# A fused attention and FFN block on one core: another prologue, weight maxima by TensorE, and u turned in four blocks

## The chip, the cores and the metric

One core of a Trainium2 chip runs the whole program in one launch. The metric is the device time of that launch in microseconds: the median of several runs for a verdict, and one profiled execution for all rows of the trace. TensorE is called PE in the rows, VectorE DVE, ScalarE ACT, GpSimd POOL and SyncE SP; PEld is TensorE's weight load.

## The reference, cut to what matters

```python
mod = (silu(c) @ w_mod).reshape(B, 6, 1, -1)           # c: (2, 512), w_mod: (512, 3072)
sa, ca, ga, sb, cb, gb = (mod[:, n] for n in range(6))
ga = sign(ga) * max(abs(ga), 0.25)                      # the same for gb
h = layernorm(x) * (1 + ca) + sa                        # x: (2, 4096, 512)
u = h / norm(h) * 512 ** 0.5 * gamma
q, kv, a = split(u @ W_qkva.T, 3)                       # W_qkva: (1536, 512)
y = scan(y = sigmoid(a) * y + kv) along the sequence
x = x + ga * q * y
h = fp4(layernorm(x) * (1 + cb) + sb)                   # blocks of 16, FP4 grid times a scale
z = fp4(silu(h @ fp4(w_gate).T) * (h @ fp4(w_up).T))    # w_gate, w_up: (1408, 512)
x = x + gb * (z @ fp4(w_down).T)                        # w_down: (512, 1408)
```

All of it is f32. The kernel reaches f32 accuracy with f16 products by splitting each operand into a high and a low half, scaled by a power of two that comes from the largest absolute value of the weight. So a maximum over all 128 partitions of each weight stands ahead of its split.

## The kernel before, in words

The 8192 rows of x are worked in 16 groups of 512 (`NGA`), eight per batch, for the attention, and then in 64 tiles of 128 for the FFN. Every engine has its own instruction stream, written out by hand in the order in which it runs; semaphores tie the streams together. There is no planner.

**Prologue.** SP loads c, gamma, two of six parts of `w_mod` (lines 334 to 338), all of `W_qkva` (line 339), the first x group (340) and a third part. TensorE makes the first two modulation rows, `one_ca` and `sa` (`modulation`, line 858), on two partitions; VectorE copies them (`copy_row`, 1038), and SP writes them to DRAM and reads them back spread over all partitions (lines 245 and 248). TensorE turns `W_qkva` into 12 tiles (871) through four banks; ScalarE writes the high half `wq_hi` (721), VectorE the low half `wq_lo` (1080). The maximum of `W_qkva` is a reduction on VectorE (1059) followed by an all-reduce over partitions on GpSimd (517). TensorE then makes `ga` (879) and the three FFN rows `one_cb`, `sbb`, `gb` (858), all ahead of the first group. The last of these rows gets the 0.25 floor (`keep_away`, 1046 to 1049).

**u of a group.** `stats` and `mean_var` on VectorE (1020, 1025); `adaln` on GpSimd: four small ops (523 to 529), then for each of four blocks of 128 rows a multiplication with `one_ca` (535) and an addition of `sa` (537), fed by ScalarE's `apply` (678) and followed by its `squares` (685); five small ops give `rnorm` (540 to 546). ScalarE writes the high half `u_hi` (692), VectorE the low half `u_lo` (1031). SP then turns all of u with one DMA (`turn_u`, 358):

```python
sp.wait_ge(u_lo_ready, NJ * (i + 1))
wait(sp, q_ready, CH * (i - 1))
sp.dma_start(uT[p].rearrange("p h j k t -> p (h j k) t"), u_half.rearrange("p h j d -> p (h j d)"),
             transpose=True).then_inc(uT_loaded[p], 16)
```

**Products of a group.** For each of four column blocks m TensorE makes a, kv and q (`product`, 892), 12 matmuls of 512 columns each; ScalarE makes the decays (698), VectorE scans and multiplies (`mix`, 1140 and 1146). `product_a` waits for the mix two blocks earlier, and `turn_mix` of the group before (917) stands after m = 0 and inside m = 1. VectorE adds x (`add_x`, 1155), SP stores the result.

**FFN weights beside the groups.** VectorE takes the four maxima of the raw weights (`weight_max`, 1092) in group 0, between its mixes; SP had loaded them (365). A second all-reduce on GpSimd (577) and `weight_scales` on VectorE follow. Then each of groups 0 to 14 quantises one weight tile (11 of gate and up, 4 of down): `w_normalise` (1167 to 1175), `w_steps` on ScalarE (706), `w_round` (1183, 1186), GpSimd's `w_scales` and `w_dequantise` (560, 567), `w_hi` (712), `w_lo` (1192), and SP turns the halves (431). `W_TIMES` and, for groups 0 to 2, the later `W_LATE` say after which m each step stands. GpSimd does `adaln` of the next group ahead of the weight tile.

Of the kernel before, what the change touches and what calls it, by code (L numbers as in the profile page):

```python
# [34 lines left out]
ALU = mybir.AluOpType  # L35
ACT = mybir.ActivationFunctionType
AX = mybir.AxisListType
# [21 lines left out]
def adaln_block_kernel(nc, x, w_qkva, gamma, w_gate, w_up, w_down, c, w_mod, out):  # L59
# [17 lines left out]
    mod_dram = nc.dram_tensor("modulation_scratch", (5, B, D), F32, kind="Internal").ap()  # L77
# [5 lines left out]
    with ExitStack() as ctx:  # L83
# [42 lines left out]
        LEAD = 3  # L126

# [5 lines left out]
        def groups(eng, body):  # L133

            for b in range(B):
                for g in range(LEAD):
                    body(b * NG + g, g % 2, b, g == 0, False, "gate, up")  # L140
                middle = "down" if b == B - 1 else "gate, up"
                with eng.Fori(b * NG + LEAD, b * NG + NG - 3, 2) as i:
                    body(i, 1, b, False, False, middle)
                    body(i + 1, 0, b, False, False, middle)
                for g in range(NG - 3, NG):
                    body(b * NG + g, g % 2, b, False, g == NG - 1,
                         None if b == B - 1 and g == NG - 1 else middle)
# [20 lines left out]
        wq_nat = view(NQ * D).rearrange("p (n k) -> p n k", n=NQ)  # L168
        ga_size = view(CH * B).rearrange("p (c b) -> p c b", b=B)
        used[0] = 0  # L170
        uT = [None, None]
        uT[1] = view(KD * GT).bitcast(F16).rearrange("p (h j k t) -> p h j k t", h=2, j=NJ, k=KD)
        mixT = [view(CH * GT).rearrange("p (c t) -> p c t", c=CH) for _ in range(2)]
        xr = view(NJ * D).rearrange("p (j d) -> p j d", j=NJ)
# [3 lines left out]
        w_s = view(NBF)  # L178
        w_r = view(NBF)
        decay = [view(GT) for _ in range(2)]  # L180
# [3 lines left out]
        u_half = view(NJ * D).bitcast(F16).rearrange("p (h j d) -> p h j d", h=2, j=NJ)  # L184
        uT[0] = view(KD * GT).bitcast(F16).rearrange("p (h j k t) -> p h j k t", h=2, j=NJ, k=KD)
# [5 lines left out]
        raw_down = [t[:, :].bitcast(F32) for t in wd_flat]  # L191

# [7 lines left out]
        c_loaded, wq_loaded = sem("c_loaded"), sem("wq_loaded")  # L200
# [3 lines left out]
        mix_rows_kept, ffn_rows_kept = sem("mix_rows_kept"), sem("ffn_rows_kept")  # L204
        mix_rows_loaded, ffn_rows_loaded = sem("mix_rows_loaded"), sem("ffn_rows_loaded")
# [31 lines left out]
        ROWS = ((1, one_ca, 1.0), (0, sa, 0.0), (4, one_cb, 1.0), (3, sbb, 0.0), (5, gb, 0.0))  # L237
        NROW, NMIX = len(ROWS), 2

        def mod_row(part):  # L240

            return wmod[0:B, part, 0, :]
# [6 lines left out]


        assert KF == (B - 1) * NG + LEAD and CH == NG - LEAD - 1
        W_TURNS = 4

        W_TIMES = (-1, 0, 0, 2, 2)
        W_LATE = {0: (2, 3, 3, 3, 3), 1: (1, 2, 2, 3, 3), 2: (0, 1, 1, 2, 2)}

        def w_turns(i, kind):  # L260

            if kind == "gate, up":
                return [(w_half[:, half, w * D:(w + 1) * D], dst[:, :, bass.ds(i * P + w * F, P)])
                        for half, dst in enumerate((wgu_hi, wgu_lo)) for w in range(2)]
            return [(w_half[:, half, k0 * P:k1 * P], dst[:, k0:k1, bass.ds((i - KF) * P, P)])
                    for half, dst in enumerate((wd_hi, wd_lo)) for k0, k1 in ((0, KF // 2), (KF // 2, KF))]

        def w_width(kind):
            return 2 * D if kind == "gate, up" else F

# [25 lines left out]
        used[0] = 4 * NJ * D  # L296
# [34 lines left out]
        with nc.Block() as block:  # L331
            @block.sync
            def _(sp):
                sp.dma_start(vec_rows[0:B * KD, :], c.rearrange("b (k p) -> (b k) p", p=P)).then_inc(c_loaded, 16)
                sp.dma_start(vec_rows[B * KD:NV, :], gamma.rearrange("(k p) -> k p", p=P)).then_inc(c_loaded, 16)
                w_mod_part = w_mod.rearrange("(k p) (n m) -> n p k m", p=P, n=6)
                for part in (1, 0):
# [3 lines left out]
                sp.dma_start(wmod[:, 2], w_mod_part[2]).then_inc(wmod_loaded[2], 16)  # L341
                for n in range(NMIX):
                    sp.wait_ge(row_ready, n + 1)
                    keep_row(sp, n, mix_rows_kept)
                sp.wait_ge(mix_rows_kept, 16 * NMIX)
                for n in range(NMIX):
                    spread_row(sp, n, mix_rows_loaded)
                for part in (4, 3, 5):
                    sp.dma_start(wmod[:, part], w_mod_part[part]).then_inc(wmod_loaded[part], 16)
# [3 lines left out]

                def turn_u(i, p):
# [9 lines left out]
                def load_maximum(raw, src, w):  # L364
                    sp.dma_start(raw.rearrange("p (n k) -> p n k", k=src.shape[1]),
                                 src.rearrange("(n p) k -> p n k", p=P)).then_inc(raw_loaded[w], 16)
# [1140 lines left out]
```

## Time and profile before

| | |
|---|---|
| median of 3 runs | 2003.8 us (2003.11 to 2004.44) |
| the profiled execution | 2004.49 us; its span 2002.4 us |
| mean granted clock of TensorE | 0.987 of full |
| busy share of the span | PE 97%, PEld 47%, DVE 85%, ACT 31%, POOL 61% |
| DMA | 219.27 MB, mean 110 GB/s |

The span goes from the first to the last instruction. A busy share is an average over stages; a matmul's end is modelled. A wait is put down to the semaphore that came last.

### The profile page before, as it was taken

The page shows a single profiled execution, that of the slowest core. Times are in us where ns is not written, and L with a number is a line of the kernel's source. Part 1 is how long each engine was busy: PE and PEld are TensorE (multiplying, and loading weights), DVE is VectorE, ACT ScalarE, POOL GpSimd, SP SyncE. Part 2 cuts the span into 40 slices and gives each one's busy share as a digit, 9 for nine tenths or more (in the row PEclk, how much of TensorE's full clock was granted, in tenths as well). Part 3 has the DMA queues.
Part 4 walks back from the last instruction along what each step waited for, and adds up shares of the span by engine and source line. Part 5 has one row for each costly group of instructions (what it writes and reads, how often), then busy time and mean ns, then how long its engine had stood idle before and what let it go on. Part 6 is the DMA issues. An engine that isn't in the chain of part 4 may idle for free.

```text
span 2002.4 us, 27116 instructions
## 1 busy us (share of the span) xinstructions
PE 1940.2 (97%) x9401; PEld 931.3 (47%) x9401; DVE 1709.6 (85%) x2089; ACT 628.3 (31%) x880; POOL 1213.2 (61%) x1082
## 2 busy tenths in 40 slices
PE   4979999999999999999999999999999999999998
PEld 2334444444444444444444444444444444444443
DVE  4677878787878999999999999999999999999985
ACT  2223343433332333233233233323322322332321
POOL 2346464646444676676676676676676676776731
PEclk7989999999999999999999999999999999999999
DMA  6846656575743433433433433433433333333333
GB/s 248 290 118 160 174 150 168 149 176 150 177 102 104 95 74 72 102 73 74 103 71 76 100 71 79 99 72 81 97 71 83 94 71 85 92 71 86 85 64 73
DMA packets 417964, 219.27 MB, mean 110 GB/s; under 512 B 356310, under 2 KB 356322, under 8 KB 417900
## 3 DMA queue, kind: packets, MB, share of 16 engines
q1 hardware_dynamic: 417900, 218.44, 43.9%
q8 instruction: 38, 0.62, 0.1%
q14 instruction: 26, 0.21, 0.0%
HBM read 96.48 MB, written 33.57 MB: 65 GB/s over the span
## 4 chain that ended last, share of the span: by engine, by line
PE 85%; DVE 6%; DMA 3%; issue 2%; POOL 2%; ACT 1%; SPq 0%; DVEq 0%; POOLq 0%; ACTq 0%
PE bank L945 42%; PE bank L966 21%; PE bank L892 19%; DMA arena<-arena 3%; PE bank L917 1%; DMA arena<-in_L_attn_W_qkva_dram 1%; DVE arena L1031 1%; PE bank L858 1%; POOL arena L537 1%; POOL arena L535 1%; DVE small L1092 0%; DVE bn L1020 0%; DVE arena L1140 0%; PE bank L978 0%; DVE arena L1302 0%
## 5 line engine op out<-in xcount | busy, mean ns | idle before, releaser
L945 PE MATMUL bank<-wgu_hi,arena 128*128 128x512 f16 (+1 forms) x3072 | 869.3, 361 | 2.0 <-DVE arena L1249 2.0
L945 PE MATMUL bank<-wgu_lo,arena 128*128 128x512 f16 (+1 forms) x1536 | 555.0, 361 | 0.0
L892 PE MATMUL bank<-arena,wq_hi 128*128 128x512 f16 x1536 | 459.8, 381 | 17.9 <-DMA arena<-arena 9.0
L945 PEld LDWEIGHTS bank<-wgu_hi,arena 128*128 128x128 f16 x3072 | 300.6, 98 | 309.9 <-issue 2.3
L966 PE MATMUL bank<-wd_hi,arena 128*128 128x512 f16 x1386 | 422.3, 379 | 4.2 <-DMA arena<-arena 4.2
L892 PE MATMUL bank<-arena,wq_lo 128*128 128x512 f16 x768 | 292.4, 381 | 0.0
L966 PE MATMUL bank<-wd_lo,arena 128*128 128x512 f16 x693 | 262.6, 379 | 0.0
L892 PEld LDWEIGHTS bank<-arena,wq_hi 128*128 128x128 f16 x1536 | 150.1, 98 | 196.8 <-issue 14.7
L945 PEld LDWEIGHTS bank<-wgu_lo,arena 128*128 128x128 f16 x1536 | 150.3, 98 | 153.7
L966 PEld LDWEIGHTS bank<-wd_hi,arena 128*128 128x128 f16 x1386 | 135.6, 98 | 168.4 <-DMA arena<-arena 2.9
L1249 DVE SCALAR_TENSOR_TENSOR arena<-bank,small,arena 128x512 f32<-128x512 f32 (+1 forms) x192 | 134.1, 699 | 91.7 <-PE bank L945 85.7
L632 POOL TENSOR_TENSOR arena<-arena 128x512 f32<-128x512 f32 x63 | 153.1, 2431 | 92.5 <-DVE arena L1323 92.5
L590 POOL TENSOR_TENSOR arena<-arena,ln_eps 128x1 f32<-128x1 f32 x64 | 12.1, 190 | 302.3 <-DVE arena L1202 302.3
L740 ACT ACTIVATE arena<-arena 128x512 bf16<-128x512 f32 x64 | 40.3, 630 | 420.2 <-DVE arena L1224 420.2
L601 POOL TENSOR_TENSOR arena<-arena,one_cb 128x512 f32<-128x512 f32 x64 | 163.1, 2548 | 4.6 <-ACT arena L733 4.6
L1309 DVE TENSOR_TENSOR arena<-arena 128x1408 f32<-128x1408 f32 (+1 forms) x65 | 160.0, 2463 | 2.2
L603 POOL TENSOR_TENSOR arena<-arena,sbb 128x512 f32<-128x512 f32 x64 | 156.3, 2443 | 5.0
L754 ACT ACTIVATE arena<-bank,small 128x512 f32<-128x512 f32 (+1 forms) x192 | 122.6, 640 | 115.7 <-PE bank L945 115.7
L761 ACT ACTIVATE arena<-arena 128x1408 f16<-128x1408 f32 (+1 forms) x65 | 88.2, 1359 | 220.8 <-DVE arena L1309 220.8
L1302 DVE SCALAR_TENSOR_TENSOR arena<-arena 128x1408 f32<-128x1408 bf16 (+1 forms) x65 | 142.7, 2195 | 0.1
L1140 DVE TENSOR_TENSOR_SCAN arena<-arena,bank 128x512 f32<-128x512 f32 x64 | 81.0, 1266 | 66.7 <-ACT arena L698 50.5
L892 PEld LDWEIGHTS bank<-arena,wq_lo 128*128 128x128 f16 x768 | 75.4, 98 | 91.7 <-issue 1.9
(136 smaller groups left out, 2653.1 us busy)
## 6 DMA issues: line engine op xcount, KB each, us to landing
arena<-in_L_attn_x_dram SPq DMA_DIRECT2D x32, 1024.0 KB, 5.4
arena<-x_scratch SPq DMA_DIRECT2D x128, 256.0 KB, 3.1
x_scratch<-arena SPq DMA_DIRECT2D x16, 1024.0 KB, 4.4
out_dram<-arena SPq DMA_DIRECT2D x64, 256.0 KB, 3.1
arena<-in_L_wmod_dram SPq DMA_DIRECT2D x6, 1024.0 KB, 8.7
arena<-in_L_attn_W_qkva_dram SPq DMA_DIRECT2D x1, 3072.0 KB, 15.2
wgu_hi<-in_L_ffn_w_gate_dram SPq DMA_DIRECT2D x1, 2816.0 KB, 13.4
wgu_lo<-in_L_ffn_w_up_dram SPq DMA_DIRECT2D x1, 2816.0 KB, 10.4
```

Source lines behind the costliest of these rows:

```text
L601: pool.tensor_tensor(xn[p], xn[p], one_cb[:, b, :], ALU.mult).then_inc(f_cb_ready, 1)
L603: pool.tensor_tensor(xn[p], xn[p], sbb[:, b, :], ALU.add).then_inc(f_adaln_ready, 1)
L632: pool.tensor_tensor(gated[p], gated[p], x_res[p], ALU.add).then_inc(x2_ready, 1)
L754: act.activation(h[p][:, at:at + w], g_bank[n][:, 0:w], ACT.Silu, scale=col("gate_scale", B)[:, b:b + 1]).then_inc(silu_gate_ready, 1)
L761: act.activation(h_half[p][:, 0, cut], h[p][:, cut], ACT.Copy).then_inc(h_hi_ready, 1)
L892: last = pe.matmul(dst[m % 2][:, :].rearrange("p (j t) -> p j t", j=NJ), w[:, k, at], uT[p][:, half, :, k, :], start=(n == 0), stop=(n == ...
L945: last = pe.matmul(dst[n][:, 0:w], xT[p][:, half, k, :], wt[:, k, cut], start=(m == 0), stop=(m == 3 * KD - 1))
L966: last = pe.matmul(d_bank[p][:, :], hT[p][:, half, k, :], wt[:, k, :], start=(m == 0), stop=(m == 3 * KF - 1))
L1140: dve.tensor_tensor_scan(state[m], decay[m % 2], kv_bank[m % 2][:, :], 0.0 if first else state[m][:, GT - 1:GT], ALU.mult, ALU.add).then_i ...
L1249: dve.scalar_tensor_tensor(h[p][:, at:at + w], up_bank[n][:, 0:w], col("up_scale", B)[:, b:b + 1], h[p][:, at:at + w], ALU.mult, ALU.mult) ...
L1302: dve.scalar_tensor_tensor(h[p][:, cut], step_h[:, cut], MAGIC, t_h[:, cut], ALU.max, ALU.subtract).then_inc(hq_grid_ready, 1)
L1309: dve.tensor_tensor(blocks(h[p][:, cut]), blocks(h[p][:, cut]), sn_h[p][:, nb].unsqueeze(2).broadcast_to([P, nb.stop - nb.start, BLOCK]), ...
```

## The change

The maxima over partitions leave GpSimd: TensorE turns the column of partial maxima to rows, VectorE reduces each row and puts the results on a diagonal, and a product with ones spreads them to all partitions. `one_ca` and `sa` are made on all partitions at once, by a product with silu(c) repeated along the columns (`silu_wide`), and copied out by ScalarE; their DRAM trip goes. x is loaded first. For group 0 the multiplication and addition of `adaln` are split: GpSimd does blocks 0 and 2, VectorE blocks 1 and 3. `W_qkva` is loaded in three parts (a, kv, q) and turned in that order through seven banks: seven tiles ahead of `ga`, three between `ga` and the first product, two behind it; the first product needs only the first four split. The FFN rows move from the prologue into group 0, after a of m = 2, and their DRAM trip behind the turns of group 1. The raw weights (2816, 2816, 1408 and 1408 KB) are loaded by ScalarE's queue. The maxima of the raw weights are spread over groups 0 and 1, the weight tiles move one group later, and group 3 takes two. u is turned in four blocks, each as soon as its `u_lo` is done; products still wait for all four. The loops over groups, of one pass each, are written out.

```diff
+                sp.dma_start(xs[0], x_group[0]).then_inc(xs_loaded[0], 16)
                 for part in (1, 0):
-                    sp.dma_start(wmod[:, part], w_mod_part[part]).then_inc(wmod_loaded[part], 16)
-                sp.dma_start(wq_nat, w_qkva.rearrange("(n p) k -> p n k", p=P)).then_inc(wq_loaded, 16)
-                sp.dma_start(xs[0], x_group[0]).then_inc(xs_loaded[0], 16)
...
+                    load_modulation(part)
+                for part in (2, 1, 0):
+                    sp.dma_start(wq_nat[part], w_qkva_part[part]).then_inc(wq_loaded[part], 16)
+                load_modulation(2)
...
+                def turn_u(i, p):
                     wait(sp, q_ready, CH * (i - 1))
+                    for j in range(NJ):
+                        sp.wait_ge(u_lo_ready, NJ * i + j + 1)
+                        sp.dma_start(uT[p][:, :, j].rearrange("p h k t -> p (h k) t"),
+                                     u_half[:, :, j, :].rearrange("p h d -> p (h d)"),
+                                     transpose=True).then_inc(uT_loaded[p], 16)
...
+        GROUP_WEIGHTS = {0: (), 1: (0,), 2: (1,), 3: (2, 3), NGA - 1: ()}
+        W_TIMES = {0: (1, 1, 2, 3, 3), 1: (0, 1, 1, 2, 2), 2: (-1, 0, 0, 1, 1), 3: (2, 3, 3, 3, 3),
+                   4: (1, 2, 2, 3, 3), 5: (0, 1, 1, 2, 2)}
@@ gpsimd, adaln @@
+                    if i == 0:
+                        pool.wait_ge(mix_row_copied, 2)
+                    for n, j in enumerate((0, 2) if i == 0 else range(NJ)):
...
-                pool.wait_ge(max_ready, 2)
-                pool.partition_all_reduce(col("q_max", 2), col("q_part", 2), P,
-                                          bass.bass_isa.ReduceOp.max).then_inc(max_all, 1)
@@ scalar @@
+                apply(0, 0)
+                for n in (0, 2, 1, 3):
+                    copy_mix_row(n)
+                squares(0, 0)
+                u_hi(0, 0)
...
+                load_maximum(raw_gate, w_gate, 0)
+                decays(0, 0)
+                load_maximum(raw_up, w_up, 1)
+                for half, raw in enumerate(raw_down):
+                    load_maximum(raw, w_down[half * D // 2:(half + 1) * D // 2], 2)
@@ tensor @@
+                for n, (part, b) in enumerate(((1, 0), (1, 1), (0, 0), (0, 1))):
+                    mix_row(n, part, b)
+                for n in range(4):
+                    turn_wq(n)
+                pe.wait_ge(mix_row_copied, 4)
+                for n in range(4, 7):
+                    turn_wq(n)
+                turn_maximum(bank[3], col("part_max", 4), max_ready, max_turned)
+                spread_maximum(bank[3], col("top_diagonal", 4)[0:4, :], max_diagonal, max_all)
                 pe.wait_ge(wmod_loaded[2], 16)
+                pe.wait_ge(max_copied, 1)
...
+                for n in range(7, 10):
+                    turn_wq(n)
...
+                    if i == 0:
+                        pe.wait_ge(wq_split, KD)
+                        product_a(0, 0, 0)
+                        for n in range(10, NWQ):
+                            turn_wq(n)
...
+                        product_a(0, 0, 2)
+                        for n in range(NROW):
+                            ffn_row(n)
...
+                        if i == 1 and m == 2:
+                            pe.wait_ge(x1_ready, NJ)
+                            turn_maximum(t_bank[0], col("part_max", 4), wmax_ready, wmax_turned)
                         product_q(i, p, m)
+                        if i == 1 and m == 2:
+                            spread_maximum(t_bank[0], col("top_diagonal", 4)[0:4, :], wmax_diagonal, wmax_all)
@@ vector @@
+                def diagonal(space, turned, ready):
+                    dve.wait_ge(turned, 1)
+                    then(dve.tensor_reduce(col("top_row")[0:4, :], space[0:4, 0:P], AX.X, ALU.max))
+                    dve.tensor_scalar(col("top_diagonal", 4)[0:4, :], ident[0:4, 0:4], col("top_row")[0:4, :], None,
+                                      ALU.mult).then_inc(ready, 1)
...
+                dve.wait_ge(mix_row_copied, 2)
+                for n, j in enumerate((1, 3)):
+                    dve.tensor_tensor(u[:, j, :], u[:, j, :], one_ca[:, 0, :], ALU.mult).then_inc(ca0_ready, 1)
+                    dve.tensor_tensor(u[:, j, :], u[:, j, :], sa[:, 0, :], ALU.add).then_inc(h0_ready, 1)
+                for n, part in enumerate((2, 1, 0)):
+                    dve.tensor_reduce(col("part_max", 4)[:, n:n + 1], wq_nat[part], AX.XY, ALU.max,
+                                      apply_absolute_value=True).then_inc(max_ready, 1)
+                diagonal(bank[3], max_turned, max_diagonal)
+                u_lo(0, 0, (0, 1))
+                dve.wait_ge(max_all, 1)
+                dve.tensor_copy(col("top_max", 4), bank[3][:, P:P + 4]).then_inc(max_copied, 1)
...
+                    if i == 0:
+                        mix(0, 0, 0, 0, True)
+                        mix(0, 0, 0, 1, True)
+                        for n in range(NROW):
+                            copy_row(n)
+                        weight_max(0, raw_gate)
+                        u_lo(1, 1)
+                        mix(0, 0, 0, 2, True)
+                        weight_max(1, raw_up)
+                        stats(2, 0)
+                        mix(0, 0, 0, 3, True)
+                        mean_var(2, 0)
+                        return
```

In group 1 VectorE's order is: mix of m = 0, half of `add_x`, the two maxima of `w_down`, the other half, mix of m = 1, `u_lo` of group 2, `w_normalise` of the first weight tile, `diagonal`, mix of m = 2, `weight_scales`.

## Rows read from the trace of the kernel before

**Rows 1.** Who TensorE waited for in the whole run: total, times, longest.
```profile
PE bank L892 <- DMA arena<-arena: 9.0, 6, 3.5
PE bank L892 <- DVE arena L1146: 8.1, 2, 7.3
```
**Rows 2.** Chain that ended last, in order of time: start, length, what.
```profile
28.67 7.34 issue
...
138.54 8.17 DMA arena<-arena
...
146.76 9.61 PE bank L892 x36
...
163.30 25.90 PE bank L892 x120
```
**Rows 3.** Timeline of TensorE, prologue: start, length of the whole piece, instructions, idle before.
```profile
7.01 8.61 PE L858 MATMUL bank<-arena,silu_c 128*2 128x512 f32 x16 [3.96 <-DMA arena<-in_L_wmod_dram]
...
29.35 3.67 PE L871 MATMUL bank<-ident,arena 128*128 128x128 f32 x16 [9.63 <-DVE wq_lo L1080]
...
45.73 6.83 PE L879 MATMUL bank<-silu_c,arena 128*128 128x2 f32 x32
...
66.50 0.59 PE L892 MATMUL bank<-arena,wq_hi 128*128 128x512 f16 x2 [0.82 <-issue]
```
**Rows 4.** Timeline of VectorE, prologue and group 0.
```profile
15.66 0.68 DVE L1038 TENSOR_SCALAR arena<-bank 2x512 f32<-2x512 f32 x1 [2.75 <-PE bank L858]
17.73 6.55 DVE L1059 TENSOR_REDUCE small<-arena 128x1 f32<-128x6144 f32 x1 [1.39 <-DMA arena<-in_L_attn_W_qkva_dram]
...
88.29 6.01 DVE L1092 TENSOR_REDUCE small<-wgu_lo 128x1 f32<-128x5632 f32 x1
94.22 2.73 DVE L1031 SCALAR_TENSOR_TENSOR arena<-arena,rnorm 128x512 f16<-128x512 f32 x4
```
**Rows 5.** Windows: keep-away row, statistics with mean, mix, a restart of TensorE, normalising.
```profile
core 0: us, PE busy (x) PEld busy (x) DVE busy (x) ACT busy (x) POOL busy (x), PEclk, DMA share, GB/s
65.72:68.75 3.03, 2.25 (x11) 1.10 (x12) 2.87 (x5) 0.00 (x0) 0.00 (x0) 1.00 0.00 0
68.88:71.77 2.89, 2.89 (x15) 1.36 (x14) 2.85 (x8) 1.97 (x2) 0.00 (x0) 1.00 0.49 100
102.85:104.86 2.01, 0.00 (x0) 0.00 (x0) 1.97 (x4) 0.00 (x0) 0.39 (x1) 0.50 0.15 28
105.00:109.00 4.00, 4.00 (x10) 1.43 (x11) 3.79 (x9) 0.04 (x1) 0.00 (x0) 0.50 0.00 0
138.37:141.68 3.31, 3.31 (x17) 1.53 (x16) 3.21 (x6) 0.00 (x0) 1.19 (x1) 1.00 0.92 286
```
**Rows 6.** Timeline of GpSimd, u of group 1.
```profile
71.85 0.20 POOL L523 TENSOR_TENSOR rstd<-mv,ln_eps 128x4 f32<-128x4 f32 x1 [19.53 <-DVE mv L1025]
...
74.64 1.28 POOL L535 TENSOR_TENSOR arena<-arena,one_ca 128x512 f32<-128x512 f32 x1 [0.93 <-ACT arena L678]
```
**Rows 7.** Timeline of ScalarE, u_hi of group 1.
```profile
88.06 2.56 ACT L692 ACTIVATE arena<-arena,rnorm 128x512 f16<-128x512 f32 x4 [1.72 <-POOL rnorm L546]
```
**Rows 8.** Timeline of GpSimd, group 11.
```profile
454.95 2.65 POOL L535 TENSOR_TENSOR arena<-arena,one_ca 128x512 f32<-128x512 f32 x1
```
**Rows 9.** Timeline of VectorE, group 11: w_round beside that op, first u_lo.
```profile
456.50 2.57 DVE L1186 SCALAR_TENSOR_TENSOR arena<-arena 128x1408 f32<-128x1408 bf16 x1
...
466.59 2.79 DVE L1031 SCALAR_TENSOR_TENSOR arena<-arena,rnorm 128x512 f16<-128x512 f32 x1 [0.37 <-ACT arena L692]
```
**Rows 10.** Line 438, the turn of an FFN tile (a quarter of u's size).
```profile
L438 SPq DMA_TRANSPOSE arena<-arena x64: 1231/1232/1260, 608.9 to 1934.5; - x64
...
DMA to landing us min/median/max: 3.0/3.1/3.9
```
**Rows 11.** Line 358, the turn of u: issue in ns, then landing.
```profile
L358 SPq DMA_TRANSPOSE arena<-arena x16: 4778/4830/6652, 57.0 to 574.6; - x16
...
DMA to landing us min/median/max: 6.7/6.7/8.2
```
**Rows 12.** Timeline of SP: an issue with many loads outstanding.
```profile
78.77 5.74 SPq L423 DMA_DIRECT2D arena<-in_L_attn_x_dram  x1
```

More of the change, by code:

```diff
@@ L131, in wait, with groups @@
                 eng.wait_ge(s, value)
-        def groups(eng, body):
+        def groups(body):
             for b in range(B):
[L139 to L147, printed above, removed]
+                for g in range(NG):
+                    body(b * NG + g, g % 2, b, g == 0, g == NG - 1)
         def tiles(eng, body):
@@ L480, in slot @@
                         load_residual(i + 1, 1 - p)
-                groups(sp, group)
+                groups(group)
                 turn_x(0, 0)
@@ L767, in steps_of_h, with group @@
                     act.activation(step_h[:, cut], h[p][:, cut], ACT.Abs, scale=TO_STEP).then_inc(hq_step_ready, 1)
-                def group(i, p, b, first, last, kind):
-                    more = not (b == B - 1 and last)
-                    step_at, hi_at = W_LATE.get(i, W_TIMES)[1::2] if isinstance(i, int) else W_TIMES[1::2]
+                def group(i, p, b, first, last):
+                    more = i < NGA - 1
                     def weights(at):
-                        if kind and at == step_at:
-                            w_steps(i, kind)
-                        if kind and at == hi_at:
-                            w_hi(i, kind)
+                        for w in weights_of(i):
+                            if at == times_of(w)[1]:
+                                w_steps(w)
+                            if at == times_of(w)[3]:
+                                w_hi(w)
+                    if i == 0:
+                        apply(1, 1)
+                        decays(0, 1)
+                        squares(1, 1)
+                        decays(0, 2)
+                        u_hi(1, 1)
+                        decays(0, 3)
+                        return
                     decays(i, 0)
@@ L850, in _, with mix_row @@
                 pe.transpose(bank[3][:, 0:NV], vec_rows[:, :], ident[0:NV, 0:NV]).then_inc(vec_turned, 1)
-                def modulation(n):
+                def mix_row(n, part, b):
+                    pe.wait_ge(wmod_loaded[part], 16)
+                    for k in range(KD):
+                        last = pe.matmul(bank[n][:, :], silu_wide[:, b, k, :], wmod_part(part)[:, k, :],
+                                         start=(k == 0), stop=(k == KD - 1))
+                    last.then_inc(mix_row_ready, 1)
@@ L860, in modulation, with turn_wq @@
                     last.then_inc(mod_ready, 1)
-                pe.wait_ge(silu_ready, 1)
-                for n in range(NMIX):
-                    modulation(n)
-                pe.wait_ge(wq_loaded, 16)
-                for n in range(KD * 3):
-                    k, part = n // 3, n % 3
-                    if n >= 4:
-                        pe.wait_ge(wq_split, n - 3)
+                def turn_wq(n):
+                    part, k = WQ_TILES[n]
+                    pe.wait_ge(wq_loaded[part], 16)
+                    wait(pe, wq_split, WQ_AFTER[n])
@@ L1382, in group @@
                     weights(3)
-                groups(dve, group)
+                groups(group)
                 dve.wait_ge(wT_loaded, 16 * W_TURNS * (NGA - 1))
```

449 lines of the change are left out of this document (241 added, 208 removed).

## The prediction

> **What bounds the kernel now.** I read the waits of TensorE first, because it is the engine that hardly rests. In the whole run its long-lived product lines wait in two places only: 9.0 us in six waits for a turned u (DMA, L892; the longest 3.5) and 8.1 us in two waits for VectorE's mix (the longest 7.3) [rows 1]. So past the prologue nearly every microsecond is TensorE's own, and one saved before group 2 comes off the end. The chain that ended last says the same: before group 2 it runs through VectorE, GpSimd, DMA and an "issue" stretch of 7.34 us behind GpSimd's first all-reduce; from 146.76 it is 120 matmuls in 25.90 us, 0.216 each, group after group [rows 2]. TensorE's timeline shows what it does before: modulation rows at 7.01, turned tiles, ga, and only at 66.50 the first product [rows 3].
>
> Group 2 is my mark. It begins at 146.76, and its first 36 matmuls take 9.61 us where 36 at 0.216 are 7.78: the clock had fallen [rows 2]. Its effective start is 146.76 + 1.83 = 148.6. I work out the same moment for the changed kernel.
>
> **The timetable after the change.** Each step starts with the last of what it needs.
>
> *Loads.* The first 1 MiB part of w_mod lands at 7.01 [rows 3], the W_qkva load four MiB later at 17.73 [rows 4]: 2.68 us per MiB. Now x comes first: x at 7.0, part 1 at 9.7, part 0 at 12.4. LayerNorm of x is done while the rows are made, and costs nothing; with 8 us of slack it would also hide a 7.34 us issue gap like that of [rows 2].
>
> *Two rows on all partitions.* Four f32 products instead of two. The two of before end 15.66 − 7.01 = 8.65 us after they begin; the second takes 2.75 + 0.68 = 3.43 [rows 3, 4], so the first takes 5.2, at half clock for a while. Now 9.7 + 5.2, then three times 3.43: 14.9, 18.4, 21.8, 25.2. GpSimd waits for the first and third copies: 21.8 + 0.7 (as VectorE's 0.68 copy) = 22.5. The two DRAM trips of these rows go.
>
> *u of group 0.* Scale and shift are split: GpSimd two blocks (four ops of 1.28 [rows 6]), VectorE two (four of about 0.68, as u_lo: 2.73 for four [rows 4]). Side by side that would be over at 25.2 on VectorE and 27.7 on GpSimd. But a GpSimd op of this kind took 2.65 next to a VectorE op with two SBUF inputs, and VectorE's took 2.57 [rows 8, 9]; 2.65 is 1.28 plus a wait. So they take turns: 4 × 1.28 + 4 × 0.68 = 7.8, both free at about 30.3. I take this end.
>
> *Maxima of W_qkva.* VectorE begins them only then: the 6.55 us reduction, now in three parts [rows 4]: 36.9. Turn, diagonal and spread are four hops, each put at 0.2 as the smallest GpSimd op [rows 6]; they replace the all-reduce: 37.6 with waits. Meanwhile u_hi is ready (the tail from the last add to u_hi is 88.06 − 74.64 − 8 × 1.29 = 3.1 [rows 6, 7]: 33.4). Two u_lo (1.4) and a copy: 39.2. Behind this copy TensorE's queue holds ga's 32 small matmuls (6.83 us) and three tiles (0.92 each at half clock [rows 3]): 39.2 + 6.8 + 2.8 = 48.8. The scale chain, the first four weight splits (about 44.7) and the turned u (about 45.2) are earlier. Group 0 starts at 48.8, against 66.50.
>
> *Group 0.* Before the FFN rows stand 84 matmuls (18.1), two tiles (1.0) and the cold start: a restart after an idle stretch ran at 0.50 clock from 105 to 109 [rows 5], so 1.9 is lost. 48.8 + 21.0 = 69.8. Three rows at 3.43: 80.1. Their cover is gone, but they were ahead of group 0 before, so this moves and does not add. VectorE then does in order: last row with keep-away 3.0 [rows 5], first weight maximum 6.0, u_lo of group 1 2.7 [rows 4], mix 2.0 [rows 5], second maximum 6.0, statistics of group 2 2.5, mix 2.0, mean 0.3: 104.6. Nothing hides these 24.5 us: TensorE only needs u_lo out of them for group 1, but group 2 hangs on the last.
>
> *Group 1.* From the mean to u_hi took 88.06 − 71.85 = 16.2 [rows 6, 7]; u_lo 3.4 more: 124.2. VectorE's queue then has the first weight tile's normalising, 3.3 [rows 5], ahead of the diagonal for the weight maxima, and **TensorE waits for that diagonal** between m = 2 and m = 3: 124.2 + 3.3 + 0.7 = 128.2. This is the wait that the change adds; queued behind it are the last 36 matmuls of group 1. TensorE itself would be there at about 123.8: u_lo of group 1 ends at 91.8, its blocks land by 96.6, 108 matmuls take 23.3, two turns of mix about 2, the restart 1.9. So it stands 4.4 us, then 7.8 + 1.9: group 2 at 137.9. GpSimd's second all-reduce and its gap are gone, but behind this queue they bring nothing.
>
> Gain at group 2: 148.6 − 137.9 = **10.7 us**.
>
> *u in four blocks.* A block of a quarter is the transfer that x has later: issue 1.23, landing 3.1 [rows 10]; the whole u needs 4.83 to issue and 6.7 to land [rows 11]. Ready blocks come 0.68 apart, issues 1.23, so the last lands 3 × 1.23 + 3.1 = 6.8 after the first u_lo, 4.75 after the last: 1.9 earlier than now. In the last four groups the first u_lo took 2.79 next to GpSimd, so there too the other three follow close behind it [rows 9]. The waits there are 9.0 − 3.5 = 5.5 us in five [rows 1]. VectorE and GpSimd, not the transfer, set their pace, so the lead counts once: **1.9 us**, ends 0 and 5.5. SP's queue holds the turns no longer than before (4 × 1.23 against 4.83), and the weight loads behind them go out no later. In group 0 the FFN rows' DRAM trip, the first weight loads and the x tile to be added move behind the turns of group 1, to about 94 to 100; VectorE adds that tile near 107 and has until about 117, when the second mix is due, so some us of lateness are covered there.
>
> *Weights a group later.* Two tiles fall in group 3, with the late times that groups 0 to 2 had. By [rows 5] a tile's normalising is 3.3 us of VectorE, and the quarter blocks give 1.9 us back; I take 0, ends 0 and 3. Unrolled loops keep the same bodies: 0.
>
> **Sum.** The profiled execution took 2004.5 us, its span of 2002.4 and 2.1 around it: 2004.5 − 10.7 − 1.9 = 1991.9, predicted 1992. The median of the runs, 2003.8, is 0.7 lower; I make no use of that. Unknown prices: without the turn-taking of VectorE and GpSimd −5.1; no clock loss at the added wait −1.9; late groups −3.6 or +1.9; two tiles in group 3 up to +3.
>
> **Rivals.** *A shorter VectorE chain.* If the diagonal is there when TensorE comes, the 4.4 us and its restart of 1.9 go: 1985.6. For it: 4.4 us is the difference of two long sums. Against: the order on VectorE is fixed, with 24.5 us ahead of group 2's u.
>
> *ScalarE held by its loads.* The raw weights, 8.25 MiB, are now issued by ScalarE; with many loads outstanding one issue held SP for 5.74 us [rows 12]. Three stand right behind the first decay, ahead of group 1's LayerNorm and the second decay; VectorE's copies of the FFN rows come behind that decay's mix, and the third row needs the first copied. Free at about 55 + 17 = 72, ScalarE gives the second decay near 76, the copy near 79, and the third row, due at 76.7, starts 2.4 us late: 1994.3, with a slower queue 1998. Against: SP's own loads are nearly through by then.
>
> *The gain is not passed on.* One more GpSimd gap of 7.34 us [rows 2] behind group 0's cover, in the chain to group 2's u, gives 1999.2; with 3 us for the two tiles 2002, no change. Against: GpSimd keeps no all-reduce, and its LayerNorm at 71.85 started on VectorE's word, with no such gap [rows 6].
>
> *Slower: blocks that land one after another.* If a block starts when the one before has landed, four need 12.4 us, 10.3 after the last u_lo instead of 6.7. That is 3.6 us in each of 14 groups, 51; less an estimated 1 to 2 us of slack in the nine that do not wait now: 2004.5 − 10.7 + 37 = 2031. It decides from about 8 us after the last u_lo. Against it: landing minus issue is 1.9 us for a quarter and for the whole [rows 10, 11], so a transfer flows while it is issued.
>
> The Trainium skill speaks for this rival: "DMA: Bandwidth & Descriptors", section "Anatomy of one DMA — SWDGE (gpsimd) path", gives each DMA about 2.0 us of fixed cost, measured on GpSimd's queue, and its section "Bandwidth" wants them batched to 1 MiB; paid in series, three more blocks would be 6 us a group. The 1.9 us above agrees with its fixed part; whether it is paid in series no row here shows.
>
> **How the numbers follow.** Forecast 0.60, shorter chain 0.17, held ScalarE 0.11, not passed on 0.08, slower 0.04. A measurement here can tell about 0.2%, 4 us. Faster: the first three, 0.88; same 0.08; slower 0.04. The range reaches from the forecast with the −5.1, −1.9 and some of the late groups, 1982, to the held ScalarE with 3 us for the late groups and some of the gap, 2000.
>
> **What would show it.** In the profile after: the first product near 49, with ga and three tiles just ahead; stretched GpSimd adds near 22 to 30; a TensorE wait on VectorE late in group 1, near 125 to 128, and group 2 near 138; no all-reduce and no issue gap; transposes of 1.23 us in fours; smaller DMA waits from 444 on, earlier by 11. A first product before 45, or no wait in group 1, would put the time below the forecast; ScalarE idle behind its own issues, or block landings above 6 us, above it.

## The result and the profile after

The changed kernel takes 2000.56 us in the median of 20 runs (1997.79 to 2003.29) against 2003.39 of the kernel before in 20 runs beside it: a ratio of 0.9986, 95% interval 0.998 to 0.9993. The gain is about 2.8 us where 12 were forecast. The profiled execution took 2000.1 us, its span 1998.3; the two profiled spans differ by 4.1 us, and the marks below add up to that and not to the 2.8 of the medians.

The timeline of TensorE after (start, length of the whole piece, instructions, idle before) answers to [rows 3]:

```profile
35.34 0.37 PE L904 MATMUL bank<-ident,small 128*4 128x128 f32 x1 [6.56 <-DVE small L1152]
...
37.82 6.96 PE L926 MATMUL bank<-silu_c,arena 128*128 128x2 f32 x32 [0.89 <-DVE small L1157]
44.64 1.09 PE L897 MATMUL bank<-ident,wd_lo 128*128 128x128 f32 x4
45.52 1.91 PE L897 MATMUL bank<-ident,wd_hi 128*128 128x128 f32 x8
47.23 0.80 PE L937 MATMUL bank<-arena,wq_hi 128*128 128x512 f16 x2
...
95.55 1.03 PE L937 MATMUL bank<-arena,wq_hi 128*128 128x512 f16 x2 [4.68 <-DMA arena<-arena]
...
126.11 0.58 PE L909 MATMUL bank<-small,vec_rows 4*128 4x4 f32 x2 [3.61 <-DVE small L1092]
```

The prologue does what it was to do: the first product at 47.2 and not at 66.5 (forecast 48.8), ga and three tiles just ahead of it, and near the end of group 1 the new wait for the diagonal, 3.6 us (forecast 4.4). Who TensorE waited for between 30 and 640 (total, times, longest; compare [rows 1]):

```profile
PE bank L937 <- DMA arena<-arena: 9.9, 5, 4.7
PE bank L904 <- DVE small L1152: 6.6, 1, 6.6
PE bank L909 <- DVE small L1092: 4.2, 2, 3.6
PE bank L962 <- DVE arena L1249: 3.1, 1, 3.1
```

The last line is new: a wait for VectorE's addition of x, which before had none over 1.8 us, its one wait of this kind. To see where it stands, I take one mark in each group from TensorE's timelines, the start of the group's first transposes of x1 (it comes 36 matmuls after the group's start):

| mark, us | before | after | gained so far |
|---|---|---|---|
| group 2 | 156.2 | 143.6 | 12.6 |
| group 4 | 222.3 | 209.3 | 13.0 |
| group 5 | 255.2 | 251.7 | 3.5 |
| group 11 | 452.1 | 448.7 | 3.4 |
| FFN, first tile | 619.5 | 613.0 | 6.5 |
| end of span | 2002.4 | 1998.3 | 4.1 |

So 12.6 us were won by group 2, and 9.5 went in one piece between the marks of groups 4 and 5. The windows of groups 2 to 5 of the changed kernel, from the start of each to the start of the next, say it too (columns as in [rows 5]):

```profile
core 0: us, PE busy (x) PEld busy (x) DVE busy (x) ACT busy (x) POOL busy (x), PEclk, DMA share, GB/s
135.97:168.80 32.83, 32.83 (x162) 15.88 (x160) 24.57 (x33) 12.89 (x23) 17.64 (x19) 1.00 0.68 175
168.80:201.60 32.80, 32.80 (x162) 15.92 (x160) 22.68 (x28) 12.69 (x22) 17.76 (x19) 1.00 0.62 169
201.60:242.32 40.72, 34.62 (x161) 16.60 (x159) 28.38 (x39) 13.85 (x23) 19.52 (x21) 0.96 0.56 137
242.32:275.20 32.88, 32.88 (x153) 15.64 (x154) 24.00 (x32) 13.85 (x23) 18.91 (x20) 0.95 0.64 160
```

Group 4 lasts 40.72 us where its neighbours last 32.8, with 6.1 us of idle TensorE, and group 5 begins at a fallen clock (0.95 over the group, 0.55 in its first 3.7 us). VectorE, which does the tile's work, is not full in either group: it rests for 10.1 us in group 3 and for 12.3 in group 4. The chain that ended last, in order of time (start, length, what), shows what group 5 waited for:

```profile
196.08 1.29 SPq L380
...
198.05 3.23 DMA arena<-in_L_ffn_w_up_dram
201.29 1.23 DVE arena L1261
...
204.51 2.47 DVE bn L1099 x4
206.97 1.19 DVE arena L1234
...
209.23 1.12 DVE arena L1277
210.37 1.24 DVE arena L1280
...
211.68 1.94 POOL arena L569
213.61 0.17 POOL rstd L525
...
223.63 8.44 DMA x_scratch<-arena
...
233.88 3.85 SPq L380
...
239.17 3.10 DMA arena<-arena
```

Read downwards: SyncE issues the blocks of u(4), then the load of tile 3, the second tile of group 3; VectorE's normalising (L1261) has been waiting for it, 4.3 us, since SyncE can load tile 3 only when VectorE is done with tile 2. Behind the normalising, in VectorE's order, stand the statistics of group 5 (L1099) and the last mix of group 3 (L1234), whose x additions fall into group 4; then the tile's rounding (L1277, L1280). GpSimd multiplies by the tile's scale (L569) and only then begins the LayerNorm of group 5 (L525). The rest is the ordinary chain to u(5), each piece late, with a store of x1 that lands in 8.4 us (4.3 in the median) and a block that takes 3.85 us to issue. Two ways to u(5) end together: the first `u_lo` is done at 232.06 (VectorE L1110, from 231.37), and at 232.06 the store has landed. SyncE reached that store late too, behind tile 3's four turns, which had waited for VectorE's last step on the tile (L1286, done at 216.0).

Later the blocks do help: the waits at the starts of groups 12 to 15 were 5.2 us in four and are 2.2 in three, 3.0 less. In the FFN 2.4 us are lost again; 1.7 of it is the second down product, 33 matmuls in 8.98 us after and 7.29 before, at a fallen clock (0.81). The FFN's code is the same in both kernels, and this stretch also differs between executions: 1382.9 us before, 1384.2 in `e14_before_narrow`, 1382.5 to 1385.4 in runs of the changed kernel with edits elsewhere; the second down product is short in `e10_narrow` (7.3 us) and long in `e13_store_first` (9.0).

### The profile page after: what moved, and what is told of

It is laid out like the page before. It is cut to its first block, busy times and chain, and to the rows that moved or that the text cites. A ratio compares the mean times of both kernels' runs of the same rounds, so it can differ in the third digit from the quotient of the medians.

```text
span 1998.3 us, 27056 instructions
## 1 busy us (share of the span) xinstructions
PE 1950.1 (98%) x9423; PEld 937.8 (47%) x9423; DVE 1710.9 (86%) x2102; ACT 631.8 (32%) x884; POOL 1206.8 (60%) x1076
## 4 chain that ended last, share of the span: by engine, by line
PE 80%; DVE 8%; POOL 4%; issue 2%; DMA 2%; ACT 2%; SPq 1%; ACTq 1%; DVEq 0%; POOLq 0%
PE bank L1017 42%; PE bank L1038 21%; PE bank L937 15%; POOL arena L537 1%; POOL arena L539 1%; DMA arena<-arena 1%; DVE arena L1110 1%; PE bank L962 1%; SPq L380 1%; ACTq L724 1%; PE bank L878 1%; DVE arena L1234 1%; DVE small L1188 0%; DVE arena L1396 0%; DVE bn L1099 0%
## 5 line engine op out<-in xcount | busy, mean ns | idle before, releaser
L1234 DVE TENSOR_TENSOR_SCAN arena<-arena,bank 128x512 f32<-128x512 f32 x64 | 81.1, 1267 | 78.7 <-ACT arena L707 62.2
```

The costliest lines, as they stand in the source:

```text
L1234: dve.tensor_tensor_scan(state[m], decay[m % 2], kv_bank[m % 2][:, :], 0.0 if first else state[m][:, GT - 1:GT], ALU.mult, ALU.add).then_i ...
```

## The experiments

Theory A: the second tile in group 3 costs what is missing. Theory B: the block transposes do, queued beside loads and stores. Theory C: the FFN takes back whatever is gained early. All edits are against the changed kernel unless said otherwise; ratios are to the kernel before, with 95% intervals. The changed kernel's own is 0.9986 (0.998 to 0.9993). A line of three dots stands for code left out. The expectations put a gate/up tile at 8.6 us of VectorE; by the rows it is 6.8 (3.2 normalising, 2.4 rounding, 1.2 for its low half).

### No pair, u whole, both, the pair in group 14

`e1_single`:

```
-GROUP_WEIGHTS = {0: (), 1: (0,), 2: (1,), 3: (2, 3), NGA - 1: ()}
+GROUP_WEIGHTS = {0: (), **{g: (g - 1,) for g in range(1, NGA - 1)}, NGA - 2: (NGA - 3,), NGA - 1: ()}
...
```

The last down tile is left out, and its columns are zero.

> No group takes two weight tiles: group i takes tile i-1, and the last down tile is left out (its columns are zeroed by GpSimd instead). Theory A (the second tile in group 3 makes the last mix of that group and all behind it late): group 4 takes 32.8 to 33.5 us in place of 40.7, and the time falls by 6 to 8 us against the changed kernel, to about 1993.5. Theory B (the four block transposes of u queue behind a weight load and a store, whichever group has them): group 4 still stands over 3 us above 32.8, time 1997 to 1999. Theory C (whatever is gained early is given back by the FFN stage): about 2000.

Measured: 1990.1 us, 0.9931 (0.9917 to 0.9944). The window from 207 to 250, first of the changed kernel, then of this one:

```profile
207.00:250.00 43.00, 36.89 (x165) 17.31 (x163) 28.76 (x41) 15.34 (x26) 22.09 (x24) 0.92 0.52 132
```
```profile
207.00:250.00 43.00, 43.00 (x213) 21.02 (x212) 33.35 (x39) 18.30 (x33) 26.55 (x28) 1.00 0.53 147
```

TensorE never rests here. Theory A holds and theory C falls: the early gain reaches the end. The price, 10.4 us, is above even A's own 6 to 8, but it holds the work of the tile that is left out.

`e2_whole` makes `turn_u` one DMA that waits for all four blocks, as the kernel before had it (group 0 keeps its four):

```
-for j in range(NJ):
-    sp.wait_ge(u_lo_ready, NJ * i + j + 1)
+sp.wait_ge(u_lo_ready, NJ * (i + 1))
...
```

> From group 1 on u is turned by one DMA of 32 blocks, as before the change; group 0 keeps its four. Theory A: group 4 stays at 39 to 41 us; the issue goes from 5.4 to 4.8 us and the last landing comes about 1.5 to 2 us later, so the three waits of groups 11 to 15 grow by 1 to 2 us each: time 1999 to 2004. Theory B: group 4 falls to 34 to 36 us and the time to about 1995. Theory C: about 2000.

2004.5 us, 1.0005 (0.9996 to 1.0014): 4 us slower than with blocks. Groups 6, 7 and 12 to 15 wait for u, 0.9 to 1.8 us each. Group 4 is as slow as ever, 40.8 us from its start to that of group 5. So theory B, which asked for 34 to 36, falls.

`e3_both`:

```
 the edits of e1_single and e2_whole
```

> The edits of the two kernels above together. Theory A: about 1993.5, within 2 us of the first alone. Theory B: 3 to 6 us below the first alone, since the blocks' price goes too. If four blocks are a gain that the prediction put at 1.9 us of loss: 2 to 4 us above the first alone.

1990.7 us, 0.9936 (0.9923 to 0.995): 0.6 above `e1_single`, which the intervals do not separate. So blocks are worth some 4 us while a pair makes u late, and nothing that can be measured without it.

`e4_late`, against `e1_single`, with the last tile done and the early and late times at the pair:

```
-NGA - 2: (NGA - 3,)
+NGA - 2: (NGA - 3, NGA - 2)
```

> All weight tiles are done; the group with two is group 14 (both down tiles, 1408 columns wide) in place of group 3. Theory A with a price that moves with the pair: group 4 at 33, group 15 some 8 us longer, time about 2000. Theory A with the price only where GpSimd, the store and the load meet in that way: about 1994, at most 2 us above the kernel without the last tile.

2005.4 us, 1.0007 (0.9998 to 1.0016). Group 5 is 8.3 us earlier than in the changed kernel (243.4), and from group 15's mark to the FFN's it takes 43.8 us, not 30.2. The price moves with the pair. It is higher there, 15 us against `e1_single`, but not like for like: the pair is two down tiles, which are wider, and one of them is the tile that `e1_single` leaves out.

### The last tile at the tail, and two waits of the prologue

`e5_tail`:

```
+GROUP_WEIGHTS = {0: (), **{g: (g - 1,) for g in range(1, NGA)}}
...
 weights(3)
+if i == NGA - 2:
+    w_normalise(NW - 1)
```

> All weight tiles are done and no group takes two: group i takes tile i-1, and of the last down tile VectorE's first part and ScalarE's steps stand at the very end of group 14, the rest at the start of group 15. Theory A (the price belongs to two tiles inside one group): about 1991 to 1994, group 4 at 32.8. Rival (the last tile costs its time wherever it stands, as it did in group 14): group 15 and the FFN's start some 6 to 10 us later than in the kernel without it, time 1997 to 2001.

1998.8 us, 0.9976 (0.9965 to 0.9987). Groups 1 to 14 run as without the last tile, then the FFN starts 9.0 us later (614.2 against 605.2): the rival was right. There VectorE prepares the first FFN tiles, and TensorE waits 3.2 us for a mix and 3.3 us for a DMA ahead of the first gate and up products.

`e6_diagonal`:

```
-weights(1)
 if i == 1:
     diagonal(t_bank[0], wmax_turned, wmax_diagonal)
+weights(1)
```

> In group 1 VectorE's diagonal of the weight maxima stands ahead of the first weight tile's normalisation (3.2 us of work) and not behind it. Theory: the wait before the spread falls from 3.6 us to 0.4 or less, the 1.5 us of slower matmuls behind it go, and group 2 begins 3 to 4.5 us earlier; if group 4's end follows, time 1996 to 1997.5. Rival (group 4's end is set by the chain VectorE to GpSimd, which does not begin earlier): group 2 earlier, but group 5 at the same place, time 2000.

2000.1 us, 0.9982 (0.9973 to 0.9992), no change. The 3.6 us wait is gone and group 2's mark stands at 139.4 (143.6), but group 5's at 252.7 (251.7). The rival's outcome holds. The gain of 4.2 us does not last until group 4, though: 2.3 are left at group 3's mark (174.1, was 176.4) and nothing at group 4's (209.8, was 209.3). Groups 3 and 4 now begin with waits for u of 1.2 and 0.8 us, and group 4's first transposes wait 1.7 us for a mix.

`e7_order`:

```
-weight_max(0, raw_gate)
 u_lo(1, 1)
+weight_max(0, raw_gate)
```

> In group 0 VectorE takes the second halves of u(1) (2.7 us) ahead of the first weight maximum (6.0 us). Theory: the transposes of u(1) begin about 4 us earlier and the 4.7 us wait at group 1's start falls to 1 us or none; what is gained there is partly spent at the wait before the spread, since the VectorE chain to u(2) is not shorter: group 2 begins 0 to 2 us earlier, time 1998.5 to 2000.5. Rival (ScalarE, held 10 us by the loads it issues, is what makes u(1) late): the wait stays above 3 us.

2001.9 us, 0.9989 (0.998 to 0.9998). The wait for u(1) is gone, so the rival, ScalarE, is not what made u(1) late. But two waits for mixes (3.5 and 2.3 us) and 6.1 at the spread took its place, and group 2 is 3.5 us later where 0 to 2 earlier was expected.

`e8_three`:

```
 the edits of e5_tail, e6_diagonal and e7_order
```

> The three edits above together. If their gains add: the first one's time less 3 to 6 us, 1985 to 1990. If group 2's earlier start is spent again in the following groups: within 1.5 us of the first one's time.

1998.1 us, 0.9974 (0.9962 to 0.9985): 0.7 below `e5_tail`, which the intervals do not separate. The early gain was small here, 1.4 us at group 2's mark, and 0.2 is left of it at group 4's.

### What in the pair costs

`e10_narrow`:

```
 def w_width(w):
+    if w == 3:
+        return BLOCK
```

> Of the second tile of group 3 all loads, turns, waits and the order stay, but VectorE, ScalarE and GpSimd work on 16 of its 1024 columns, so that its work is all but left out. If the work of the tile on the engines is the price: group 4 at 32.8 to 34, time 1992 to 1994. If the late load (VectorE idle 4.3 us ahead of the normalisation) and the eight transposes in SyncE's queue are: group 4 still 36 to 39 us, time 1996 to 1999.

1991.8 us, 0.994 (0.9925 to 0.9955). The same window:

```profile
207.00:250.00 43.00, 43.00 (x217) 21.52 (x215) 30.39 (x48) 17.97 (x32) 25.74 (x29) 1.00 0.57 148
```

VectorE still waits 4.4 us for the tile's load here, and SyncE still issues the eight transposes of the two tiles, and TensorE does not rest. So it is the engines' work on the tile, and what waits for it: tile 3's turns are out at 214.5 and the store of x1 has landed at 222.9, where the changed kernel has 222.9 and 232.1. The run does not divide the price among the three engines. The early gain reaches the end here too.

`e11_dq_vector` takes two steps of tile 3 from GpSimd; VectorE does both behind its rounding:

```
+if w != 3:
     w_scales(w)
     w_dequantise(w)
...
```

> The second tile stays where it is, but its scale and its multiplication by it (0.2 and 1.9 us on GpSimd) are VectorE's, so that GpSimd's chain to u(5) begins at the mean, not behind the tile. If GpSimd's queue is what carries the delay: u(5)'s chain begins some 4.5 us earlier (2.4 of rounding, 1.9 of its own), group 4 falls to 35 to 37 us, time 1995 to 1997. If the late mix and load stall carry it: group 4 stays above 38, time 1999 to 2001.

1999.1 us, 0.9978 (0.9969 to 0.9988): 1.4 us less, which the intervals do not separate from the changed kernel. GpSimd begins the LayerNorm of group 5 0.1 us after group 4's mark and not 4.3, but the first block of u(5) leaves only 0.8 us earlier, counted from that mark: the store of x1, for which SyncE waits, lands at 232.4. So freeing GpSimd alone does not bring u(5) forward. What GpSimd's share is worth stays open, as VectorE has more to do here.

`e9_across`, with that edit too; times from 4 on lie in the next group:

```
-3: (2, 3, 3, 3, 3)
+3: (3, 3, 4, 5, 5)
...
+if i == 4 and at == -1:
+    w_round(3)
+    w_dequantise(3)
+if i == 4 and at == 0:
+    w_lo(3)
...
+if i == 4:
+    turn_weights(3)
```

> Group 3 still begins two tiles, but of the second one the normalisation stands behind the last mix and the mean of u(5), its rounding at the start of group 4, its two GpSimd steps are done by VectorE, its second halves stand before the second pair of x additions of group 4, and its load and turns move with them. Theory A (the pair costs because it stands ahead of that mix and of GpSimd's chain to u(5), not because of its 8.6 us of VectorE work as such): group 4 falls from 40.7 us to 33 to 36 and the time to 1991 to 1995. Rival (VectorE simply has no room for 8.6 us more in two groups): group 4 and group 5 together stay 6 us or more above 65.6, time 1998 to 2002.

1997.5 us, 0.9969 (0.9957 to 0.9981). The time lies between theory A's and the rival's. From mark to mark group 4 takes 38.9 us, was 42.4: the order, with GpSimd's two steps moved, is worth 3.6 us there. What ends last now is SyncE. VectorE begins its `u_lo` at 226.40, 0.7 us each, but in this kernel's chain the first block leaves only at 230.01:

```profile
217.26 1.64 DVE arena L1306
...
219.87 1.19 SPq L413
...
225.03 4.47 DMA x_scratch<-arena
...
230.01 1.23 SPq L380
...
231.33 3.61 SPq L380
```

The tile's last step on VectorE (L1306) lets SyncE load the next tile and turn this one (L413); only then comes the store of x1, and behind it the blocks (L380). VectorE's room alone does not give the price: with one tile it is busy for 25.5 us of a group's 32.8 in `e1_single`, so that a second of 6.8 would just fit.

`e12_across_diagonal`:

```
 the edits of e9_across and e6_diagonal
```

> The first kernel of this call with the diagonal of the weight maxima ahead of the first tile's normalisation. If the gain of 4.2 us at group 2 that the diagonal alone gave is kept once the pair costs little: 3 to 4 us below the first kernel of this call. If it is spent again by group 5: within 1 us of it.

1995.2 us, 0.9962 (0.9948 to 0.9975): 2.2 below the one before, which the intervals do not separate. The marks say the same: 4.9 us earlier at group 2, 1.9 at group 4, 2.4 at the FFN. Groups 3 and 4 again wait for u, 1.3 and 0.9 us.

### What is left: SyncE's order, and the account of before

`e13_store_first`, on top of the last one:

```
-if i == 4:
-    turn_weights(3)
...
 sp.dma_start(x1_group[i - 1], xr).then_inc(x1_stored, 16)
+if i == 4:
+    turn_weights(3)
 sp.wait_ge(x1_stored, 16 * i)
```

> The kernel with the tile across two groups and the early diagonal, and in group 4 SyncE issues the store of x1 ahead of the next tile's load and the tile's four transposes (6.4 us of issue), which then run while the store lands (4.5 us). If SyncE's order is what sets the end of group 4 now: u(5)'s blocks begin 2 to 3 us earlier, the 3.8 us wait falls to 1 to 2, time about 2 us below the one without (1995.2). If VectorE sets it: no change within 1 us.

1993.4 us, 0.9948 (0.9935 to 0.9962), the fastest kernel here that does all the work: 7 us below the changed one. It is 1.8 below the one before, near the 2 that was expected if SyncE's order sets the end of group 4, though the intervals overlap. The wait fell from 3.8 to 2.4.

`e15_single_diagonal`:

```
 the edits of e1_single and e6_diagonal
```

> One tile for each group, the last one left out, and the diagonal of the weight maxima ahead of the first tile's normalisation. If without the pair an earlier group 2 is kept to the end: 3 to 4.5 us below the kernel without the early diagonal (1990.1), 1985.5 to 1987. If another limit stands behind the pair: within 1.5 us of it, 1988.5 to 1990.5.

1987.9 us, 0.9919 (0.9906 to 0.9933): 2.2 below `e1_single`, between the two, and the intervals overlap. Group 2 is earlier by 7.1 us in the profiled executions, group 4 by 4.2: two short waits for u (1.3 and 0.8 us in groups 3 and 4) keep a part. So a limit behind the prologue is there without a pair too.

`e14_before_narrow`, an edit of the kernel before; normalising, steps, rounding and scaling of its first tile work on 16 columns:

```
-def w_width(kind):
+def w_width(kind, i=None):
+    if isinstance(i, int) and i == 0:
+        return BLOCK
...
```

> The kernel before, with the scaling and rounding of its first weight tile (in group 0) done on 16 of the 1024 columns, so that 7.3 us of VectorE's 8.6 on it are left out; load, copies, turns and order stay. If the change only moved a price that before paid too: group 2 starts 5 to 9 us earlier and the time is 1994 to 1998.5. If the tile was covered in before by the wait for GpSimd's reductions and the loads: within 2 us of before, 2001.5 to 2003.5.

1998.2 us, 0.9971 (0.996 to 0.9982), 5.9 us less. Group 2's mark is at 147.9, not 156.2: the 3.5 us wait for u(2) of [rows 1] is gone. So the kernel before paid for its early tile too, 8.3 us at the mark on which the prediction was built. 4.4 of them are left at group 4's mark, where a wait for u of 2.2 us has come.

`e16_xr_behind`:

```
-sp.dma_start(xr, x_group[i]).then_inc(xr_loaded, 16)
 if 0 < i < NGA - 1:
     turn_u(i + 1, 1 - p)
+sp.dma_start(xr, x_group[i]).then_inc(xr_loaded, 16)
```

> The changed kernel with one edit: in groups 1 to 14 SyncE issues the load of x for the residual behind the four transposes of u, not ahead of them. If the load is what makes the blocks slow: no block takes over 2 us to issue (4.0 us at most before), the wait at group 5's start falls from 3.0 us to about 0.5 and the waits at groups 14 and 15 (1.0 and 0.9 us) go: time 1996 to 1998. If something else in the queues does (the weights' loads, the store): no change, 2000 to 2001.

2004.0 us, 1.0003 (0.9994 to 1.0012), slower. The summary of the transposes of u (issue in ns, least, median and longest; then issue to landing), first of the changed kernel, then of this one:

```profile
L380 SPq DMA_TRANSPOSE arena<-arena x60: 1231/1287/4016, 88.3 to 571.5; - x60
...
DMA to landing us min/median/max: 3.1/3.5/6.8
```
```profile
L380 SPq DMA_TRANSPOSE arena<-arena x60: 1232/1282/1497, 88.8 to 577.0; - x60
...
DMA to landing us min/median/max: 3.1/3.3/4.6
```

The load did make the blocks slow. But now it lies ahead of tile 3's load, for which VectorE waits longer (VectorE's waits between 168 and 330: total, times, longest; it was 4.6, 2, 4.3):

```profile
DVE arena L1261 <- DMA arena<-in_L_ffn_w_up_dram: 12.8, 5, 7.9
```

So the load is what slowed the blocks, as the first theory had it, and the time came out the other way. With the same move on the fastest kernel (`e17_best`):

```
-sp.wait_ge(x1_stored, 16 * i)
...
+turn_u(i + 1, 1 - p)
+sp.wait_ge(x1_stored, 16 * i)
 sp.dma_start(xr, x_group[i]).then_inc(xr_loaded, 16)
-turn_u(i + 1, 1 - p)
```

> The kernel with the tile across two groups, the early diagonal and the early store, with the load of x behind the transposes of u too, and the wait for the store behind them. If the load makes the blocks slow: 2 to 4 us below the kernel without it (1993.4), 1989.5 to 1991.5. If not: 1993 to 1994.

1996.2 us, 0.9966 (0.9954 to 0.9978), slower than 1993.4. VectorE waits 3.3 us for tile 3's load, and TensorE 4.6 us for an x addition behind it on VectorE.

## Why the prediction was wrong

It said 1992 us, 1982 to 2000; the median is 2000.56. By its own steps:

- *Timetable to group 2.* Near in every mark: first product 47.2 (48.8), the added wait 3.6 us (4.4), group 2 at 135.8 (143.61 less 36 matmuls; 137.9). Gain 12.6 us against 10.7. The turn-taking of VectorE and GpSimd was there, a little shorter: VectorE free at 28.7, GpSimd at 29.8, not 30.3. The rival of a shorter VectorE chain did not come, as the wait for the diagonal stayed.
- *Weights a group later.* This step failed. "Two tiles fall in group 3, with the late times that groups 0 to 2 had … I take 0, ends 0 and 3" measured 9.5 us between two marks; without the pair the time falls by 10.4 (the last tile's own work is left out there too), with only the engines' work on tile 3 left out by 8.8. It counted only the tile's normalising, 3.3 us, and set against it 1.9 us of faster blocks that its sum counts as a gain already. It did not ask what stands behind the tile: on VectorE the last mix and u(5)'s statistics, and in SyncE's queue the turns, the store of x1 and the blocks of u(5), which wait for the tile's last step. And it took the late times of the kernel before as free, where `e14_before_narrow` shows that its first tile cost 8.3 us at the mark and 5.9 in the end. By that, a part of the 12.6 us was a tile's price, moved from before group 2 to group 4; how large a part, no run isolates. With a tile's work all but left out on either side (`e10_narrow`, `e14_before_narrow`) the two kernels are some 6 us apart.
- *u in four blocks.* The forecast was 1.9 us (its 5.5 us of waits in five hold one of 0.3 at group 4; the late groups had 5.2 in four); the late groups gave 3.0, and the whole turn costs 4 us more in the presence of the pair. The size was off, the sign right, though without the pair the blocks bring nothing measurable.
- *Rivals.* "The gain is not passed on" had the right outcome, 1999 to 2002, with a chance of 0.08 and a GpSimd gap as its cause, which is not there. ScalarE was held: its third load kept it 10.18 us, as this chain of the changed kernel shows, and group 1's LayerNorm (L684) came behind; but the third FFN row waited 0.7 us for it, not 2.4.

```profile
51.93 1.30 ACTq L724
53.25 0.69 ACT arena L707
...
56.30 10.18 ACTq L724
66.51 1.33 ACTq L724
67.96 2.93 ACT arena L684 x4
```

- *Blocks in series* did not come: a block lands 3.5 us after its issue in the median, and they overlap. The fixed 2.0 us for each DMA that the Trainium skill gives ("DMA: Bandwidth & Descriptors", "Anatomy of one DMA — SWDGE (gpsimd) path") fits landing less issue here, 2.2 us, but is not paid in series on this queue: four DMAs in place of one left the time as it was (`e3_both` against `e1_single`).

A loss in the FFN was put at nothing, and the profiled executions show 2.4 us there.

Open: why a stretch of the FFN runs at a fallen clock in one execution and not in another, the shares of VectorE, ScalarE and GpSimd in the pair's price, and the placing of the second tile other than in groups 3, 4 and 14, 15. That ScalarE's loads cost anything was not tried by issuing them from another engine.

## What to carry to other kernels

When a change moves a piece of work to a later stage, price it there: what stands behind it in its engine's order, and which other queue waits for its last step (SyncE's turns, store and blocks here). Neither its first instruction's length (3.3 us) nor the engine's free time in that stage (32.8 less 25.5 us, more than the tile's 6.8) gave the 9.5 us that it cost. An early gain counts only up to the next stage that has its own limit, so follow the mark through some stages, and ask of each late piece in the kernel before whether it was really free: a run that leaves its work out answers that. Of two loads in one queue, moving one out of the way puts it in the way of another.

## What the runs showed of the hardware

- A transpose of a quarter of u takes 1.23 us to issue, but up to 4.02 where a 1 MiB load was issued 0.5 us ahead of the four in the same queue (3.85 for the second block of u(5)); with that load behind it, none of 60 took over 1.50.
- Issuing a load of raw weights held ScalarE for 10.18 us; it was the third of four, with 5632 KB issued in the 5.2 us before it.
- VectorE's multiplications and additions of group 0 took 0.69 us for the first and 1.64 to 1.76 for the other three, beside GpSimd's of the same kind, which took 1.59 to 1.77 where one alone takes 1.28 [rows 6]. By the times, one waits for the other. That agrees with the Trainium skill, "SBUF — State Buffer", section "SBUF: two separate sides": the two engines share a port pair that one instruction holds to its end.
- The 6.1 us that TensorE idled in group 4 cost more than themselves: behind the first wait (3.1 us) the granted clock was 0.54 from 218.6 to 222.0, near the lower of its two levels, 1.2 GHz. From 242.3 to the mark at 251.7 its 36 matmuls took 9.4 us where 36 at 0.216 are 7.8, at a granted clock of 0.55 up to 246.0, as the 9.61 of [rows 2] did before.
